# Rotary queries and keys split into f16 halves by rows and transposed by DMA instead of TensorE

**Profile.** One profiled execution on the slowest core, in us unless ns is written; L12 is line 12 of the kernel. 1 busy time (PEld: TensorE's weight loads), 2 busy tenths in 40 slices (PEclk: granted clock), 3 DMA queues, 4 the chain that ended last, 5 costly groups with the idle time before them and its releaser, 6 DMA issues.

```text
span 342.0 us, 5841 instructions; the slowest of 8 cores (338.1 to 342.0 us)
## 1 busy us (share of the span) xinstructions
PE 290.2 (85%) x2030; PEld 172.3 (50%) x2030; DVE 251.3 (73%) x483; ACT 226.5 (66%) x557; POOL 66.7 (20%) x39
## 2 busy tenths in 40 slices
PE   0056479998999999999999999996698999999896
PEld 0056366564664664755655656643333444455452
DVE  6999789678878878788778788684848377548341
ACT  7989796477888797878978876776535465503100
POOL 6177000000405404415245044000000000013000
PEclk9999889999999999999999999999869999999999
DMA  6970619414321943926907800960345999000011
GB/s 128 308 243 10 177 39 285 173 11 175 87 101 61 242 189 99 279 118 166 312 16 221 276 0 0 269 224 2 113 161 197 307 322 355 22 0 2 0 61 63
DMA packets 10253, 49.71 MB, mean 145 GB/s; under 512 B 1520, under 2 KB 2160, under 8 KB 8176
## 3 DMA queue, kind: packets, MB, share of 16 engines
q1 hardware_dynamic: 10080, 49.29, 46.1%
q10 hardware_dynamic: 144, 0.04, 0.1%
HBM read 48.28 MB, written 1.05 MB: 144 GB/s over the span
## 4 chain that ended last, share of the span: by engine, by line
PE 44%; DVE 21%; ACT 16%; issue 8%; POOL 6%; DMA 3%; DVEq 0%; ACTq 0%
PE bank L1019 10%; POOL group L556 6%; PE bank L691 6%; PE bank L693 6%; PE bank L692 6%; ACT group L551 4%; DVE group L612 3%; PE bank L794 3%; ACT work L819 3%; PE bank L776 3%; DVE group L561 2%; DMA stage<-in_wo 2%; PE bank L774 2%; ACT oT L290 2%; ACT group L607 2%
## 5 line engine op out<-in xcount | busy, mean ns | idle before, releaser
L691 PE MATMUL bank<-group,x_high 128*128 128x256 f16 (+1 forms) x256 | 83.8, 327 | 4.7 <-POOL group L556 2.8
L692 PE MATMUL bank<-group,x_high 128*128 128x256 bf16 (+1 forms) x256 | 83.5, 326 | 0.0
L693 PE MATMUL bank<-group,x_low 128*128 128x256 f16 (+1 forms) x256 | 83.4, 326 | 0.0
L1019 PE MATMUL bank<-group,oT 128*128 128x512 f16 (+1 forms) x256 | 59.1, 390 | 2.7 <-DVE work L894 1.5
L561 DVE TENSOR_TENSOR group<-stage,group 128x1536 bf16<-128x1536 f32 x26 | 45.3, 1753 | 5.6 <-ACT group L551 5.6
L551 ACT ACTIVATE group<-stage 128x1536 f16<-128x1536 f32 x32 | 47.1, 1515 | 0.1
L1019 PEld LDWEIGHTS bank<-group,oT 128*128 128x128 bf16 x256 | 25.1, 100 | 35.2 <-issue 6.3
L691 PEld LDWEIGHTS bank<-group,x_high 128*128 128x128 f16 x256 | 25.0, 98 | 24.7 <-issue 6.3
L556 POOL TENSOR_TENSOR group<-stage,group 128x1536 bf16<-128x1536 f32 x6 | 21.6, 3598 | 76.9 <-PE bank L693 76.9
L612 DVE TENSOR_TENSOR group<-stage,group 128x2048 bf16<-128x2048 f32 x12 | 27.4, 2289 | 9.7 <-ACT group L607 9.6
L693 PEld LDWEIGHTS bank<-group,x_low 128*128 128x128 f16 x256 | 25.1, 98 | 16.6
(11 more groups left out here) (187 smaller groups left out, 541.3 us busy)
## 6 DMA issues: line engine op xcount, KB each, us to landing
stage<-in_wqkv SPq DMA_DIRECT2D x32, 768.0 KB, 9.1
stage<-in_wo SPq DMA_DIRECT2D x12, 1024.0 KB, 7.5
stage<-in_base SPq DMA_DIRECT2D x8, 512.0 KB, 4.9
work<-in_wo SPq DMA_DIRECT2D x4, 1024.0 KB, 13.9
out_rows<-h_rows SPq DMA_DIRECT2D x4, 256.0 KB, 2.5
stage<-in_ag SPq DMA_DIRECT2D x1, 544.0 KB, 8.0
bias<-in_base_b SPq DMA_DIRECT2D x1, 512.0 KB, 13.1
stage<-in_lb SPq DMA_DIRECT2D x1, 512.0 KB, 5.4
```

What stands on the lines that cost most here:

```text
L691: mm(out, xh[:, c, tok], wv[0], start=(c == 0), stop=False, skip_group_check=True)
L692: mm(out, xh[:, c, tok], wv[1], start=False, stop=False, skip_group_check=True)
L693: last = mm(out, xl[:, c, tok], wv[0], start=False, stop=(c == KC - 1), skip_group_check=True)
L1019: last = nc.tensor.matmul(Y[t][y][:], m.oT[:, t, head, :], w, start=(head == 0 and part == 0), stop=(head == HEADS - 1 and part == 1))
```

**Timings so far.**

| What | Value |
|---|---|
| Median time | 343.66 us |
| Profiled execution: time, span of the shown core | 343.81 us, 342.0 us |
| TensorE, VectorE, ScalarE, GpSimd busy over the span | 85%, 73%, 66%, 20% |
| One group, 132.8 to 156.6 us: TensorE, VectorE, ScalarE busy of 23.80 us | 22.80, 19.36, 19.83 us |
| Granted clock in that stretch; DMA share | 1.00; 0.58 |
| Chain that ended last: TensorE, VectorE, ScalarE, GpSimd | 44%, 21%, 16%, 6% |

**Computes.**

```python
# 512-token rows, H = 32 query heads, KVH = 8 key-value heads, D = 128, W = 64
q, k, v = h @ Wq, h @ Wk, h @ Wv            # h: the layernormed tokens
qs, ks = softmax(q), softmax(k)
gs = log_sigmoid(k) / 16
o_lin = gla_scan(qs, ks, v, gs)             # S = S*exp(g) + k v^T ; o = q S
y = sliding_window_attn(rope(q), rope(k), v)   # softmax(q k^T / sqrt(D)) v
o = (0.5 * y + 0.5 * o_lin).astype(bf16) @ Wo
```

**Patch.** Rotated queries and keys no longer go through TensorE. VectorE leaves the rotated values in place, in f32 with tokens in rows; ScalarE writes the f16 high half and VectorE the low half, still in rows; SyncE issues DMA transposes of both halves, two per step for queries (one for each 64 tokens) and one per group for keys. TensorE transposes only the decayed queries and keys. SyncE's loads of later weights are issued in each step behind that step's transposes, and some weight splits and stages have new places in the lists of ScalarE and VectorE.

```diff
+    def turned(sp, n):
+        g = n // TILES
+        if n % TILES == 0:
+            sp.wait_ge(kr_low, g + 1)
+            positive(sp, sc_done, TILES * (g - 1))
+            sp.dma_start(KRT[:, g % 2]..., KRS..., transpose=True).then_inc(kt_in, 16)
+        sp.wait_ge(qr_low, n + 1)
+        positive(sp, sc_done, n)
+        for b in range(2):
+            sp.dma_start(QT[:, b]..., QRS[own(b)]..., transpose=True).then_inc(qt_in, 16)
...
         def transposes(n, p):
-            nc.tensor.transpose(KRP, KR[:, g % 2, t, :], ident[:])
             nc.tensor.transpose(KDP, KD[:, g % 2, t, :], ident[:]).then_inc(kt_done, 1)
-            for h in range(GRP):
-                nc.tensor.transpose(TQ[:, h, :], QR[:, p, h, :], ident[:])
...
         def scores(n, p):
             positive(pe, pt_copied, n)
             mm(SC, m.identb[:], m.maskb[:]..., start=True, stop=False, skip_group_check=True)
-            pe.wait_ge(qt_copied, 2 * (n + 1))
-            pe.wait_ge(qt_low, n + 1)
-            pe.wait_ge(kt_copied, n + 1)
+            pe.wait_ge(qt_in, 32 * (n + 1))
+            pe.wait_ge(kt_in, 16 * (n // TILES + 1))
...
+            pe.wait_ge(qt_copied, n + 1)
+            pe.wait_ge(kt_copied, n + 1)
...
+        def q_high(n, p):
+            act.wait_ge(q_roped, n + 1)
+            positive(act, qt_in, 32 * n)
+            a(QRS[:, 0]..., t1[:]..., ACT.Copy).then_inc(qr_high, 1)
+        def k_high(g):
+            act.wait_ge(k_roped, g + 1)
+            positive(act, kt_in, 16 * g)
+            a(KRS[:, 0]..., kt1[:]..., ACT.Copy).then_inc(kr_high, 1)
...
-        run([("kvc", None), ("kg", None), ("tc", 1), ("ke", None), ("qe", 0), ("d", None), ("o", 2), ("se", 1)],
-            [("tc", 1), ("qe", 0), ("o", 2), ("se", 1)],
+        run([("kvc", None), ("kg", None), ("tc", 1), ("kh", None), ("ke", None), ("qe", 0), ("d", None), ("o", 2), ("se", 1), ("qh", 0)],
+            [("tc", 1), ("qe", 0), ("o", 2), ("qh", 0), ("se", 1)],
...
-        def t_low(n, p):
-            dve.wait_ge(kt_high, n + 1)
-            v.tensor_tensor(KRT[:, 1, :], KRP, KRT[:, 0, :], ALU.subtract).then_inc(kt_copied, 1)
-            dve.wait_ge(qt_copied, 2 * n + 1)
-            v.tensor_tensor(QT[:, 1]..., TQ[:]..., QT[:, 0]..., ALU.subtract).then_inc(qt_low, 1)
+        def q_low(n, p):
+            dve.wait_ge(qr_high, n + 1)
+            v.tensor_tensor(QRS[:, 1]..., t1[:]..., QRS[:, 0]..., ALU.subtract).then_inc(qr_low, 1)
+        def k_low(g):
+            dve.wait_ge(kr_high, g + 1)
+            v.tensor_tensor(KRS[:, 1]..., kt1[:]..., KRS[:, 0]..., ALU.subtract).then_inc(kr_low, 1)
...
-        run([("kr", None), ("ptm", 2), ("tl", 1), ("qm", 0), ("sm", 1), ("qr", 0), ("kd", None), ("qd", 0), ("sp", 1)],
-            [("qm", 0), ("ptm", 2), ("tl", 1), ("qr", 0), ("qd", 0), ("sm", 1), ("sp", 1)],
+        run([("kr", None), ("ptm", 2), ("qm", 0), ("sm", 1), ("kl", None), ("qr", 0), ("kd", None), ("qd", 0), ("sp", 1), ("ql", 0)],
+            [("qm", 0), ("ptm", 2), ("qr", 0), ("sm", 1), ("qd", 0), ("ql", 0), ("sp", 1)],
...
-            highs.update({(n - 1, "o"): w[:1], (n - 1, "se"): w[1:2], (n, "se"): w[2:], (n + 1, "qe"): aux})
-            lows.update({(n - 1, "sm"): w[:1], (n, "kr"): w[1:2], (n, "sp"): w[2:3]})
+            highs.update({(n - 1, "se"): w[:2], (n, "qh"): w[2:], (n + 1, "o"): aux})
+            lows.update({(n - 1, "sp"): w[:1], (n, "kr"): w[1:2], (n, "ql"): w[2:3]})
             aside += [(n + 1, w[3])] + [(n + 2, k) for k in aux]
+            for step, pieces in ((n - 1, w[:2]), (n, w[2:3]), (n + 1, w[3:]), (n + 2, aux)):
+                loads.setdefault(step, []).extend(k + STAGE for k in pieces if k + STAGE < len(PIECES))
...
-            for k in range(PAIRS, len(PIECES)):
+            for k in range(PAIRS, 2 * PAIRS + STAGE):
                 wts["load"](sp, k)
-            for x in range(WO_N):
+            for n in range(STEPS):
+                att["turned"](sp, n)
+                for k in loads.get(n, []):
+                    wts["load"](sp, k)
+                for x in wo_loads.get(n, []):
+                    wo["load"](sp, x)
+            for x in range(WO_ALONG, WO_N):
                 wo["load"](sp, x)
```

More of the change, by code:

```diff
@@ L67 @@
 WO_EARLY = 3
+WO_ALONG = 5
 def wo_slot(m):
@@ L624, in attention_stage @@
     W = Region(m.work, m.work_words)
+    QRS, QT = W.take(2, GRP, DH, dt=F16), W.take(2, 2, GRP, POS, dt=F16)
+    KRS, KRT = W.take(2, TILES, DH, dt=F16), W.take(2, 2, TILES, P, dt=F16)
     KV = W.take(2, TILES, KVW)
@@ L627, in attention_stage @@
     kx, gate, Ek, eGn = (W.take(TILES, DH) for _ in range(4))
-    eG, KR, KD = (W.take(2, TILES, DH) for _ in range(3))
+    eG, KD = (W.take(2, TILES, DH) for _ in range(2))
     kt1, kt2 = (W.take(TILES, 2, DH // 2) for _ in range(2))
@@ L632, in attention_stage @@
     snb, ssum, srs = (W.take(2, 4) for _ in range(3))
-    E, QR, QD = (W.take(2, GRP, DH) for _ in range(3))
+    E, QD = (W.take(2, GRP, DH) for _ in range(2))
     t1, t2 = (W.take(GRP, 2, DH // 2) for _ in range(2))
-    QT, ET = W.take(2, 2, GRP, POS, dt=F16), W.take(2, GRP, POS)
-    KRT, KDT = W.take(2, P, dt=F16), W.take(P)
+    KDT, ET = W.take(P), W.take(2, GRP, POS)
     Es, PR = (W.take(2, 4, POS) for _ in range(2))
@@ L639, in attention_stage @@
     QP, KVP = bank[0:2], bank[2][:].rearrange("p (t d) -> p t d", t=TILES)
-    TQ, TE = (bank[i][:].rearrange("p (h d) -> p h d", h=GRP) for i in (3, 4))
+    TE = bank[3][:].rearrange("p (h d) -> p h d", h=GRP)
     KG = bank[5][:].rearrange("p (i d) -> p i d", i=4)
-    G, KRP, KDP = KG[:, 0:TILES, :], KG[:, TILES, :], KG[:, TILES + 1, :]
+    G, KDP = KG[:, 0:TILES, :], KG[:, TILES, :]
     SC = bank[6][:, 0:4 * POS].rearrange("p (j t) -> p j t", j=4)
@@ L654, in attention_stage @@
         ("kabs_done", "knegexp_done", "kln_done", "gate_ready", "G_done", "eG_done"))
-    t_done, kt_done, qt_copied, kt_high, kt_copied, qt_low = (sem(n) for n in
-        ("t_done", "kt_done", "qt_copied", "kt_high", "kt_copied", "qt_low"))
+    t_done, kt_done, qt_copied, kt_copied = (sem(n) for n in ("t_done", "kt_done", "qt_copied", "kt_copied"))
+    qr_high, qr_low, qt_in, kr_high, kr_low, kt_in = (sem(n) for n in ("qr_high", "qr_low", "qt_in", "kr_high", "kr_low", "kt_in"))
     sc_done, smax_ready, sexp_done, srs_ready, p_ready = (sem(n) for n in
@@ L663, in attention_stage @@
         kv_copied, q_done, o_copied, q_read, qexp_done, qt_copied)
-    m.kt_copied, m.pt_copied, m.qt_low = kt_copied, pt_copied, qt_low
+    m.kt_copied, m.pt_copied = kt_copied, pt_copied
     def run(even, odd, fns, beside):
@@ L675, in run @@
                 beside(n, name)
+    def turned(sp, n):
[3 more added lines that the diff above has]
+            positive(sp, sc_done, TILES * (g - 1))
+            sp.dma_start(KRT[:, g % 2].rearrange("p x t n -> p (x t) n"), KRS.rearrange("p x t d -> p (x t d)"), transpose=True).then_inc(kt_in, 16)
+        sp.wait_ge(qr_low, n + 1)
+        positive(sp, sc_done, n)
+        for b in range(2):
+            sp.dma_start(QT[:, b].rearrange("p x h n -> p (x h) n"), QRS[own(b)].rearrange("p x h d -> p (x h d)"), transpose=True).then_inc(qt_in, 16)
     def constants_low(pool):
@@ L720, in transposes @@
             g, t = n // TILES, n % TILES
-            pe.wait_ge(q_roped, n + 1)
             pe.wait_ge(q_decayed, n + 1)
-            pe.wait_ge(k_roped, g + 1)
             pe.wait_ge(k_decayed, g + 1)
-            positive(pe, qt_copied, 2 * n)
+            positive(pe, qt_copied, n)
             positive(pe, kt_copied, n)
-            positive(pe, qt_low, n)
-            positive(pe, o_copied, n - 1)
-            nc.tensor.transpose(KRP, KR[:, g % 2, t, :], ident[:])
             nc.tensor.transpose(KDP, KD[:, g % 2, t, :], ident[:]).then_inc(kt_done, 1)
-            for h in range(GRP):
-                nc.tensor.transpose(TQ[:, h, :], QR[:, p, h, :], ident[:])
             for h in range(GRP):
@@ L766, in scores @@
             mm(SC, m.identb[:], m.maskb[:].unsqueeze(1).broadcast_to([P, 4, POS]), start=True, stop=False, skip_group_check=True)
-            pe.wait_ge(qt_copied, 2 * (n + 1))
-            pe.wait_ge(qt_low, n + 1)
-            pe.wait_ge(kt_copied, n + 1)
+            pe.wait_ge(qt_in, 32 * (n + 1))
+            pe.wait_ge(kt_in, 16 * (n // TILES + 1))
             for hp in range(H2):
                 for b in range(2):
-                    rows = lambda x: QT[:, x, b, 2 * hp:2 * hp + 2, :].rearrange("p h t -> p (h t)")
+                    rows = lambda x: QT[:, b, x, 2 * hp:2 * hp + 2, :].rearrange("p h t -> p (h t)")
                     for i, (x, y) in enumerate(((0, 0), (0, 1), (1, 0))):
-                        mm(SC[:, 2 * hp + b, :], rows(x), KRT[:, y, own(b)], start=False, stop=(i == 2), skip_group_check=True)
+                        mm(SC[:, 2 * hp + b, :], rows(x), KRT[:, (n // TILES) % 2, y, n % TILES, own(b)], start=False, stop=(i == 2), skip_group_check=True)
+            pe.wait_ge(qt_copied, n + 1)
```

(63 more changed lines are left out.)

**Estimate beforehand.** TensorE looked like the limit of each 23.8 us group; about 0.9 us saved, less about 0.2 and 0.5, left 0.2 to 0.3 us, 2 us over seven groups, plus perhaps 1 us at the end: 341 us, range 335 to 354.

**Effect.** Change in run time: +13.6%.

The changed kernel is slower: the ratio to the kernel before is 1.136 (95% interval 1.130 to 1.142), which is 390.4 us against 343.7 us. The median of all 11 runs is 405.87 us (390.38 to 406.53), because in most of them some cores had a lower TensorE clock still, in the profiled one in the last stage (0.81 on core 2 from 330 us); such runs are left out of every ratio here, and the profile is read on core 4, which had 1.00 there.

What follows compares the result with a forecast made beforehand.

Steps and rivals of the forecast that it cites:

- the halves of queries and keys: Even step: VectorE's low halves leave the scores' path, about 0.9 us; the query's high-half copy, about 0.5 us, joins ScalarE.
- the wait for the DMA: Even step's scores: a new wait for two 128 KB DMA transposes, expected to land in 4 to 5 us, just in time.
- the gain on TensorE: Five f32 transposes fewer per step, 0.55 us a step, 8.7 us over 16 steps, most of it not on the path.
- the transposes land in time: Even step's queries: low half ready near 160.3 us, scores start near 165.0, the pair lands in 4 to 5 us.
- a gain of 1 us at the end: End of attention, where nothing hides the halves: perhaps 1 us more gained.
- The way to a slower kernel that was named: A transpose costs more than a plain copy: pair takes 7 us, scores wait some 2 us each group, 356 us.
- the gain of 0.2 to 0.3 us per group: Steady groups: about 0.9 us saved, against about 0.2 us for the mask matmul and 0.5 us for ScalarE's copy.
- The rival: Theory set before the experiments: time is lost through the DMA transposes' landing, issue time or loads behind them; no chance given.

**Why the prediction was wrong.**

The forecast was 341 us with a range of 335 to 354 us, and the kernel took 390.4 us.

- **The step that failed: the other work in the rows was taken as staying where it costs nothing.** The sum counted the transposes, the halves of queries and keys and the wait for the DMA. It left out that the change also moves the split of the feed-forward weights on ScalarE from behind the query exponential to behind the output copy. At the old place, 2.03 us of split filled a wait for TensorE; at the new one it stands between the output copy and the score exponential, which every group needs. With the new places of the weight splits alone, and no DMA transpose at all, the kernel before became 1.057 times as long, 363 us, and its groups 26.4 us in place of 23.8. Waits for the loads of these weights, which the change issues later, add little: 1.1 us in the whole changed kernel.
- **The main cause of the 47 us is that VectorE then meets GpSimd: 20 us.** From the output copy to the copy of the next group's keys ScalarE now takes 7.8 us (157.77 to 165.55 us) instead of 4.5 (166.90 to 171.35 us), and VectorE's key rotation then starts just as GpSimd starts the low halves of the same weights: two operations took 2.33 us each instead of 0.42. In each of the five groups two operations, of the key rotation or the gate and the weight split behind it, were held like this, and VectorE was busy 271 us in place of 251. With GpSimd writing zeros at the same places, reading nothing, they took 0.41 and 0.42 us, VectorE was busy 252 us, and the kernel took 370.5 us. That meeting is 20 us of the loss, with what it does to the clock. The Trainium skill, "SBUF — State Buffer", section "Who interferes with whom", says that a VectorE instruction with two SBUF inputs contends with a GpSimd instruction that reads SBUF and not with one that only writes it; these runs agree, 2.33 us beside the subtraction and 0.41 us beside the write. The delay alone doesn't bring the two together: in the kernel before with the new places of the weight splits VectorE was busy 252 us, so not held. What else in the change does was not tried.
- **The clock added to it.** After TensorE's wait of 7.60 us the granted clock is down: 0.50, the lower of its two levels (1.2 and 2.4 GHz), from 173.9 to 177.7 us, and 0.88 over the group, against 1.00 before; the twelve score matmuls take 0.85 us there and 0.51 us earlier in the same group. This lies within the lengths given here and was not tried by itself.
- **Steps of one ladder.** Length of a group, and the kernel's time: before, 23.8 us and 343.7 us; changed, without the feed-forward splits, 24.4 us and 358.3 us; with them, but GpSimd not reading, 27.1 us and 370.5 us; the whole change, 31.5 us and 390.4 us. So 15 us, 12 us and 20 us: the rest of the change, the splits and loads of the feed-forward weights at their new places, and the meeting with GpSimd.
- **Right: the gain on TensorE isn't on the path.** 80 transposes fewer, and TensorE waits longer: for GpSimd 4.3 us in six groups against 2.8, which is 0.25 us a group where 0.55 us was forecast, and for VectorE's probability mask 46.5 us.
- **Right in the steady part, wrong at the ends: the transposes land in time.** The forecast was 4 to 5 us for a pair, just in time. Two issue in 2.51 us, one lands 2.7 us after its issue (median), and the even step's scores start without waiting. With the transposes left out altogether the groups were still 31.2 us long. But nothing hides the first pair and the last: 3.9 and 7.3 us in the chain of the changed kernel without the feed-forward splits, where the forecast had put down a gain of 1 us at the end. That these make up most of the 15 us of the ladder is read from the chain and was not tried. The way to a slower kernel that was named, scores waiting 2 us a group for a transpose that is dear, did not come about.
- **A size off: the gain of 0.2 to 0.3 us per group.** With the feed-forward splits left out the changed kernel's group is still 0.6 us longer than before, not shorter. And the load of the output weights, ordered behind the transposes, is waited for 6.88 us there in the last group.
- **The rival, that the transposes cost the time, is half right in one sense.** With the splits back at their old place and their loads put ahead of the query transposes, the scores waited up to 5.9 us for transposes, and the kernel took 381.8 us. So the transposes are better off ahead of the loads, while in that order their own time in the steady groups is next to nothing (31.2 us a group without them on one core, 30.8 to 31.7 us with them on the four cores of that die).

**What to carry to other kernels.**

Read a diff for the work that only changes its place: an operation that filled a wait costs its full length once it stands on the chain, here 2 us of split per group. When one engine is made late by a few us, look at what runs on GpSimd at the new time, and whether VectorE's operations there read two tensors from SBUF. Look at more than one group and at the sums over the kernel: here the operations that were held differed from group to group, and VectorE's busy time showed them all. A DMA with a deadline and bulk loads in the same queue can make each other late, so ask of both orders who waits.

**What was not expected of the hardware.**

A core with a lower TensorE clock finished earlier. In the profiled execution of the changed kernel, core 1 had a granted clock of 0.82 between 85 and 245 us and core 4 had 0.88; core 1's groups took about 28 us, as the issues of its key transposes show:

```profile
142.59 1.62 SPq L686 DMA_TRANSPOSE work<-work  x1
170.74 1.29 SPq L686 DMA_TRANSPOSE work<-work  x1
198.90 1.36 SPq L686 DMA_TRANSPOSE work<-work  x1
```

In one of these groups:

```profile
163.66 0.42 DVE L955 SCALAR_TENSOR_TENSOR work<-work 128x256 f32<-128x256 f32 x1
165.18 4.64 POOL L557 TENSOR_TENSOR base_parts<-stage,base_parts 128x1024 bf16<-128x1024 f32 x2 [13.54 <-PE bank L708]
166.14 0.30 PE L774 MATMUL bank<-mask_bf,ident_bf 128*128 128x256 bf16 x1 [1.05 <-DVE work L981]
167.92 2.18 DVE L964 TENSOR_TENSOR work<-work 128x256 f16<-128x256 f32 x1
```

In four of core 1's five groups GpSimd, released by TensorE, started like this behind the key rotation and met one VectorE operation instead of two, one that the scores hadn't waited for: in this group their wait for the probability mask was 1.05 us, where core 4's group had 7.60. That core ended at 373.1 us against 390.1. This is read from two cores of one execution and was not tried by itself. On core 4 the issue of a DMA transpose of 128 KB kept SyncE for 1.2 us at the least, that of a plain load of 768 KB for 0.33 us.
